# Folding the patch weights of a ViT tower as three fp32r products, with the small loads on SyncE's queue

## Chip, cores and metric

The kernel runs on one core of a Trainium2 chip. The metric is device time in microseconds for one execution; the engines named are TensorE (PE), VectorE (DVE), ScalarE (ACT), GpSimd (POOL) and SyncE (SP, which here only issues transfers).

## The reference

128 images of 3x64x64 are cut into 16 patches of 3x16x16 each, embedded into 192 numbers, put behind a class token, and pass one transformer block. The patch weights are not given directly: they are stored for patches of 32x32 and are first folded with a pseudoinverse, which is the part that changes here.

```python
w = jnp.einsum('po,eco->ecp', pinv, proj_weight.reshape(E, C, oh * ow))   # pinv 256x1024, weights 192x3x1024
...
out = jnp.einsum('bcipjq,ecpq->bije', xp, w) + proj_bias                  # patch embedding, 192 out
...
h = concatenate([cls_tok, h])                                             # 17 tokens
h = h + attn(layernorm(h))                                                # 12 heads of 16
h = h + ffn(layernorm(h))                                                 # 768 hidden, exact gelu
```

All arrays are fp32.

## The kernel before

The program is written by hand: each engine has its own list of instructions, and semaphores tie them. The images go in G = 8 groups of 16 (256 patch tokens a group); each engine's list first has a start (the fold, the class token, embeddings of the first groups) and then a loop over the groups in which attention of group i, the feed-forward part of group i-1 and the embedding of group i+2 are interleaved by hand.

**The fold.** The contraction over the 1,024 old pixels is cut into OC = 8 chunks of 128. SyncE loads a chunk as `wt_s[:, k]` (128x576) and `pinv_s[:, k]` (128x256), lines 234 to 236, then x of group 0, wqkv, spread rows 0 and 1 (class token and patch bias, broadcast to all partitions), x(1), spread rows 2 and 3, x(2). TensorE runs two warm-up products (lines 450 to 452) and then `fold(k)` for each chunk: 2 halves of the new pixels (`ph`) by 2 halves of the 576 columns (`n`), fp32 products of 288 columns into the four banks `fold_ps`, which gather over all chunks. VectorE copies the four banks to `wf` (lines 961 to 964), and TensorE waits for all four (line 457) before it embeds group 0 with `wf`.

**Splits.** Several later products do not use fp32 but fp32r, a type that TensorE takes faster and with fewer bits. An operand is split: the high part is a rounded copy made by ScalarE (an activation Copy into an fp32r tile), the low part is VectorE's or GpSimd's subtraction of the high part from the original. A product is then a sum of products of the parts. In this way wqkv is split at lines 768 to 773 (ScalarE) and 967 to 975 (VectorE), the first feed-forward weights at 787 to 788 (ScalarE) and 1172 to 1178 (GpSimd, in the step i = -2), and x of groups 4 to 7 in `x_high` and `x_low`.

**Behind the fold.** TensorE embeds group 0 (24 records, two for each fp32 product), transposes the normalised class token, embeds group 1 and projects the class token's values, for which it needs the split wqkv (`dve_w`). VectorE's list there: statistics of the class token, the five subtractions of wqkv, the token's normalisation, then the embeddings' bias.

**Small loads.** ScalarE's queue starts with nine small loads (lines 660 to 666): the identity for transposes, two head masks, six pieces of the q and k bias. Its first activation is `first_s` (line 767), a Copy of one column that follows the wait for these nine.

**Dependencies in the group loop that the change touches.** ScalarE splits the feed-forward weights after `wfs` (line 785) and before the first transposed tile `high_1(0)`; GpSimd's part stands before its inverse square root for group 1 and is awaited by TensorE at line 608, in the step i = 1. The probabilities' copies `p_out` are counted by `act_pt`.

## Time and profile before

| | us |
|---|---|
| median of 3 runs | 214.05 |
| lowest and highest of the 3 | 213.91, 215.43 |
| the profiled execution, in all | 215.85 |
| its span, first to last instruction | 214.0 |
| TensorE busy in the span | 201.6 (94%) |
| VectorE, ScalarE, GpSimd busy | 134.2, 103.5, 30.1 |

The profile is one execution. Its times are microseconds from the start of the span unless marked ns. PE is TensorE's products and PEld its weight loads, which overlap them; SPq and ACTq are the queues on which SyncE and ScalarE issue transfers.
### The profile page before, as it was taken

To read this page: it belongs to the slowest core of one execution; us is meant where nothing else is said; L and a number is where in the kernel's file an instruction comes from. 1 tells how busy PE (TensorE), PEld (TensorE's weight loads), DVE (VectorE), ACT (ScalarE), POOL (GpSimd) and SP (SyncE) were. 2 spreads that over 40 slices of the span, in tenths; PEclk is the share of its full clock that TensorE was granted. 3 is DMA by queue.
4 is the path that set the end of the run, shared out by engine and by line. 5 is a ranking of instruction groups with operands and counts; after the bars stand their busy time and mean duration, and the time that the engine had idled before them with its cause. 6 is when DMAs were issued, how large, how long until landed. Compare 5 with 4: busy or idle time off the path is not lost.

```text
span 214.0 us, 6040 instructions
## 1 busy us (share of the span) xinstructions
PE 201.6 (94%) x2453; PEld 183.0 (85%) x2453; DVE 134.2 (63%) x390; ACT 103.5 (48%) x246; POOL 30.1 (14%) x36
## 2 busy tenths in 40 slices
PE   6999899996879999999999999999999898999995
PEld 3777899984668999899989998999899787879894
DVE  1002776985599788948894879487946656575201
ACT  0202042562338942894289418951893486253330
POOL 9100258020013001300130013001300000111000
PEclk9999999998899999999999999999999999999999
DMA  6999781633521362341230123011301121010101
GB/s 181 349 365 273 243 265 42 184 38 57 80 96 40 31 172 67 33 150 37 47 33 0 38 49 30 5 37 44 33 3 37 40 28 12 3 41 0 38 0 55
DMA packets 35963, 17.53 MB, mean 82 GB/s; under 512 B 28256, under 2 KB 33248, under 8 KB 35936
## 3 DMA queue, kind: packets, MB, share of 16 engines
q1 hardware_dynamic: 34464, 14.77, 27.3%
q10 hardware_dynamic: 1472, 2.38, 3.5%
q8 instruction: 19, 0.31, 0.6%
q14 instruction: 8, 0.07, 0.1%
HBM read 13.88 MB, written 3.27 MB: 80 GB/s over the span
## 4 chain that ended last, share of the span: by engine, by line
PE 82%; DVE 9%; ACT 3%; issue 3%; DMA 2%; POOL 0%; SPq 0%; DVEq 0%; ACTq 0%
PE d L296 35%; PE mid L296 26%; PE a_ps L296 8%; PE v L296 4%; PE a_ps L420 3%; PE a_ps L397 3%; PE v L347 2%; DMA pinv_s<-pinvt 2%; PE v L348 1%; DVE st L884 1%; DVE wt_s L926 1%; ACT qZ L695 1%; ACT pT L679 1%; DVE xT L902 1%; DVE ssum L916 1%
## 5 line engine op out<-in xcount | busy, mean ns | idle before, releaser
L1153 POOL TENSOR_TENSOR rstd<-ve,mhalf 128x2 f32<-128x2 f32 (+1 forms) x18 | 12.4, 690 | 165.1 <-DVE ve L888 165.1
L296 PE MATMUL d<-xT,win_s 128*128 128x256 f32 (+1 forms) x210 | 28.1, 287 | 1.1 <-DVE xT L902 0.7
L296 PEld LDWEIGHTS d<-xT,win_s 128*128 128x128 f32 x210 | 25.8, 188 | 2.7 <-DVE xT L902 1.2
L672 ACT ACTIVATE pexp<-ssub 128x272 f32<-128x272 f32 x16 | 6.9, 429 | 34.0 <-DVE ssub L910 34.0
L756 ACT ACTIVATE gl<-d,bin_s 128x256 f32<-128x256 f32 (+1 forms) x42 | 16.8, 484 | 6.2 <-PE d L296 6.1
L296 PE MATMUL d<-w_s,gl 128*128 128x192 f32 x108 | 19.3, 327 | 0.0
L296 PEld LDWEIGHTS d<-w_s,gl 128*128 128x128 f32 x108 | 17.7, 190 | 0.1
L907 DVE TENSOR_REDUCE smax<-mid 128x24 f32<-128x408 f32 x16 | 9.2, 577 | 13.6 <-PE mid L296 13.6
L679 ACT ACTIVATE pT<-a_ps 102x512 f32<-102x512 f32 x15 | 8.9, 597 | 14.6 <-PE a_ps L397 14.6
L296 PE MATMUL a_ps<-vbd,pT 102*32 102x96 f32 x480 | 13.0, 249 | 2.5 <-issue 1.2
L296 PE MATMUL mid<-w_s,gl 128*128 128x192 f32 x84 | 14.9, 327 | 0.0
L296 PEld LDWEIGHTS a_ps<-vbd,pT 102*32 102x32 f32 x480 | 9.8, 109 | 5.3 <-ACT pT L679 2.4
L296 PEld LDWEIGHTS mid<-w_s,gl 128*128 128x128 f32 x84 | 13.5, 190 | 0.1
L963 DVE COPY wf<-mid 128x288 f32<-128x288 f32 x2 | 0.9, 458 | 18.7 <-PE mid L296 18.7
L296 PE MATMUL d<-wfs,x_hi 128*128 128x384 f32 x48 | 11.7, 351 | 0.0
L296 PE MATMUL mid<-wt_s,pinv_s 128*128 128x288 f32 x32 | 11.4, 440 | 0.2 <-DMA pinv_s<-pinvt 0.2
L296 PE MATMUL mid<-xT,wqkv_s 128*128 128x256 f32 (+1 forms) x75 | 10.9, 291 | 0.4 <-DVE ssub L910 0.4
L296 PE MATMUL d<-wout_s,cT 96*128 96x192 f32 x60 | 11.1, 327 | 0.1
L420 PE MATMUL a_ps<-id_s,wt_s 128*96 128x128 f32 x60 | 9.6, 284 | 1.2 <-DVE wt_s L926 1.2
L296 PEld LDWEIGHTS d<-wout_s,cT 96*128 96x128 f32 x60 | 9.9, 190 | 0.4 <-issue 0.4
L916 DVE TENSOR_REDUCE ssum<-pexp 128x24 f32<-128x408 f32 x16 | 9.2, 576 | 1.6 <-ACT pexp L674 1.4
L296 PEld LDWEIGHTS mid<-xT,wqkv_s 128*128 128x128 f32 x75 | 9.5, 189 | 0.8 <-issue 0.8
(136 smaller groups left out, 433.5 us busy)
## 6 DMA issues: line engine op xcount, KB each, us to landing
x_s<-xt SPq DMA_DIRECT2D x6, 768.0 KB, 6.2
wt_s<-wt SPq DMA_DIRECT2D x8, 288.0 KB, 4.4
x_s<-xt ACTq DMA_DIRECT2D x2, 768.0 KB, 5.9
v_dram<-wt_s SPq DMA_DIRECT2D x8, 192.0 KB, 2.0
vbd<-v_dram SPq DMA_DIRECT2D x96, 16.0 KB, 2.1
out_p<-wt_s SPq DMA_DIRECT2D x8, 192.0 KB, 1.9
pinv_s<-pinvt SPq DMA_DIRECT2D x8, 128.0 KB, 5.2
w_s<-w ACTq DMA_DIRECT2D x1, 576.0 KB, 4.0
```

The costliest lines, as they stand in the source:

```text
L296: return pe.matmul(out, lhsT, rhs, start=start, stop=stop)
L347: pe.transpose(turned(bank, 2 * P)[:, 0, cols], xn[:, t, 0:P], id_s[:, :])
L348: return pe.transpose(turned(bank, 2 * P)[0:EB, 1, cols], xn[:, t, P:E], id_s[:, :])
L397: last = pe.transpose(attn_bank(s)[0:HK, (tl * 2 + hf) * P:(tl * 2 + hf + 1) * P], pexp[:, tl, hf * HK:(hf + 1) * HK], id_s[:, :])
L420: last = pe.transpose(attn_bank(s)[0:EH, (hf * 2 + tl) * P:(hf * 2 + tl + 1) * P], cx[:, tl, hf * EH:(hf + 1) * EH], id_s[:, :])
L672: act.activation(pexp[:].rearrange("p t (c k) -> p c t k", c=HSETS)[:, 0:2], ssub[:, 1:5, :].rearrange("p (c t) k -> p c t k", c=2), ACT.E ...
L679: act.activation(pT[:, s % 2].rearrange("p a b q -> p (a b q)"), attn_bank(s)[0:HK, :], ACT.Copy).then_inc(act_pt, 1)
L695: return act.activation(dst, src, ACT.Identity, bias=bqk_s[rows, blk:blk + 1])
L756: last = act.activation(gl[:, c, cols], src[:, m * w:(m + 1) * w], ACT.Gelu, bias=bin_s[:, c:c + 1])
L907: link(dve.tensor_reduce(smax[:].rearrange("p (r h) -> p r h", r=2), sc, AX.X, ALU.max))
L916: link(dve.tensor_reduce(ssum[:], pexp[:].rearrange("p a (h k) -> p (a h) k", k=NT), AX.X, ALU.add))
L1153: pool.tensor_tensor(rstd[:, ln, at:at + n], ve[:, ln, at:at + n], mhalf[:, 0:n], ALU.pow).then_inc(pool_rstd, 1)
```

## The change

The fold is computed as three fp32r products, high x high, low x high and high x low of pinv and weights. ScalarE rounds both tiles of a chunk, VectorE subtracts. The parts lie in four slots each (`FSLOTS`): those of the weights in `wqkv_s` and `win_s`, those of pinv in `x_hi` and `x_lo`, all unused at that time; from chunk 4 on ScalarE and VectorE wait until TensorE is done with the chunk four before (`pe_chunk`). For chunks 0 and 1 TensorE runs all products of one pair of parts before the next pair. Of the four bank copies VectorE keeps three and ScalarE takes the last. The nine small loads are issued by SyncE, behind wqkv. ScalarE's `first_s` is gone, its split of wqkv now follows the fold, and its split of the feed-forward weights stands behind the last q and k copies of group 0; GpSimd's part follows in the step i = 0 behind the second probability copy.

```diff
--- before.py
+++ after.py
@@ -54,6 +54,8 @@
 EPS = 1e-5
 SCALE = DK ** -0.5
 WARM = (512, 256)
+FSLOTS = 4
+NF = C * E // 2
 QKV_COLS = ((E, E + P, E - P), (2 * P, E, P))
 
 
@@ -129,7 +131,11 @@
         wfs = sb("wfs", [P, XC, 2, E], F32R)
         x_hi = sb("x_hi", [P, XC, GT], F32R)
         x_lo = sb("x_lo", [P, XC, GT], F32R)
-        first_s = sb("first_s", [P, 1])
+
+
+        wt_part = [wqkv_s[:],
+                   win_s[:].rearrange("p c n -> p (c n)")[:, 0:FSLOTS * C * E].rearrange("p (r n) -> p r n", r=FSLOTS)]
+        pinv_part = [t[:, 0:FSLOTS] for t in (x_hi, x_lo)]
 
 
         mid = ctx.enter_context(nc.psum_tensor("mid", [P, 3, 512], F32))
@@ -140,6 +146,9 @@
         last_ps = [v_ps[1], d_ps[1], d_ps[3]]
         fold_ps = [s_ps, a_ps, v_ps[0], v_ps[1]]
 
+        def wf_part(n):
+            return wf[:, n // 2].rearrange("p c e -> p (c e)")[:, (n % 2) * NF:(n % 2 + 1) * NF]
+
         def qkv_bank(p, f):
             if f == 2:
                 return v_ps[0] if v_early(p) else d_ps[0 if p else 1]
@@ -190,6 +199,8 @@
             "pe_fold", "pe_embed", "pe_t1", "pe_qk", "pe_v", "pe_s", "pe_pt", "pe_pv", "pe_ct", "pe_o", "pe_t2",
             "pe_f1", "pe_f2"))
         pe_cls_t = sem("pe_cls_t")
+        pe_chunk, act_pinv, act_wt, dve_pinv, dve_wt = map(sem, ("pe_chunk", "act_pinv", "act_wt", "dve_pinv", "dve_wt"))
+        act_fold = sem("act_fold")
         act_wf, dve_wf, act_xh, dve_xl = map(sem, ("act_wf", "dve_wf", "act_xh", "dve_xl"))
 
         act_x1, act_qk, act_exp, act_pt, act_ct, act_x2, act_g, act_w = map(sem, (
@@ -243,6 +254,13 @@
             sp.dma_start(wqkv_raw[:, 0], wqkv[:, 0]).then_inc(wqkv_in, 16)
             sp.dma_start(wqkv_raw[0:EB, 1], wqkv[0:EB, 1]).then_inc(wqkv_in, 16)
             sp.dma_start(wqkv_raw[EB:P, 1], wqkv[EB:P, 2]).then_inc(wqkv_in, 16)
+            sp.dma_start(id_s[:], ident).then_inc(small_in, 16)
+            for r in range(2):
+                sp.dma_start(mask_s[r * HALF:(r + 1) * HALF, :], hmask[0:HALF, 0:HR]).then_inc(small_in, 16)
+            for col, lo, hi, c, frm in ((2, 0, EH, 2, 0), (2, EH, P, 3, 0), (1, 0, EB, 1, P - EH), (1, EB, P, 3, P - EH),
+                                        (0, 0, EH, 0, 0), (0, EH, P, 1, 0)):
+                sp.dma_start(bqk_s[lo:hi, col:col + 1], bqkv[frm:frm + hi - lo, c:c + 1],
+                              allow_slow_non_contiguous=True).then_inc(small_in, 16)
             load_spread((0, 1))
             load_x(1)
             load_spread((2, 3))
@@ -305,13 +323,31 @@
 
             def fold(k):
 
-                pe.wait_ge(w_in[k], 32)
+                def half(ph, a, b, start, stop):
+                    for n in range(2):
+                        last = mm(fold_ps[2 * ph + n][:, 0:NF], pinv_part[a][:, k % FSLOTS, ph * P:(ph + 1) * P],
+                                  wt_part[b][:, k % FSLOTS, n * NF:(n + 1) * NF], start, stop)
+                        if stop:
+                            last.then_inc(pe_fold, 1)
+                    return last
+
+                pe.wait_ge(act_pinv, k + 1)
+                pe.wait_ge(act_wt, k + 1)
+                if k < 2:
+                    for ph in range(2):
+                        half(ph, 0, 0, k == 0, False)
+                pe.wait_ge(dve_pinv, k + 1)
+                if k < 2:
+                    for ph in range(2):
+                        half(ph, 1, 0, False, False)
+                pe.wait_ge(dve_wt, k + 1)
                 for ph in range(2):
-                    for n in range(2):
-                        last = mm(fold_ps[2 * ph + n][:, 0:288], pinv_s[:, k, ph * P:(ph + 1) * P],
-                                  wt_s[:, k, n * 288:(n + 1) * 288], k == 0, k == OC - 1)
-                        if k == OC - 1:
-                            last.then_inc(pe_fold, 1)
+                    if k >= 2:
+                        half(ph, 0, 0, False, False)
+                        half(ph, 1, 0, False, False)
+                    last = half(ph, 0, 1, False, k == OC - 1)
+                if k < OC - 1:
+                    last.then_inc(pe_chunk, 1)
 
             def embed(g, t, bank):
                 if t == 0:
@@ -454,7 +490,8 @@
 
             for k in range(OC):
                 fold(k)
-            pe.wait_ge(dve_fold, 4)
+            pe.wait_ge(dve_fold, 3)
+            pe.wait_ge(act_fold, 1)
 
             def project_group(p, f):
                 pe.wait_ge(act_x1, p + 1)
@@ -657,14 +694,6 @@
 
         @block.scalar
         def _(act):
-            act.dma_start(id_s[:], ident).then_inc(small_in, 16)
-            for r in range(2):
-                act.dma_start(mask_s[r * HALF:(r + 1) * HALF, :], hmask[0:HALF, 0:HR]).then_inc(small_in, 16)
-            for col, lo, hi, c, frm in ((2, 0, EH, 2, 0), (2, EH, P, 3, 0), (1, 0, EB, 1, P - EH), (1, EB, P, 3, P - EH),
-                                        (0, 0, EH, 0, 0), (0, EH, P, 1, 0)):
-                act.dma_start(bqk_s[lo:hi, col:col + 1], bqkv[frm:frm + hi - lo, c:c + 1],
-                              allow_slow_non_contiguous=True).then_inc(small_in, 16)
-
             def exp(s):
                 act.wait_ge(dve_sub, s + 1)
                 if s >= 1:
@@ -763,8 +792,15 @@
                 hidden(ffn_bank(g, f), (2 * f, 2 * f + 1), slice(0, GT))
 
 
+            for k in range(OC):
+                if k >= FSLOTS:
+                    act.wait_ge(pe_chunk, k - FSLOTS + 1)
+                act.wait_ge(w_in[k], 32)
+                act.activation(pinv_part[0][:, k % FSLOTS], pinv_s[:, k], ACT.Copy).then_inc(act_pinv, 1)
+                act.activation(wt_part[0][:, k % FSLOTS], wt_s[:, k], ACT.Copy).then_inc(act_wt, 1)
+            act.wait_ge(pe_fold, 4)
+            act.activation(wf_part(3), fold_ps[3][:, 0:NF], ACT.Copy).then_inc(act_fold, 1)
             act.wait_ge(small_in, 16 * 9)
-            act.activation(first_s[:], mask_s[:, 0:1], ACT.Copy)
             act.wait_ge(wqkv_in, 16 * 3)
             act.activation(wqkv_s[:, 0:2].rearrange("p c (f e) -> p c f e", e=E)[:, :, 0:3:2],
                            wqkv_raw[:].rearrange("p c (f e) -> p c f e", e=E)[:, :, 0:3:2], ACT.Copy)
@@ -784,8 +820,6 @@
             load_x(3)
             act.activation(wfs[:, :, 0].rearrange("p (c ph) e -> p ph c e", ph=2), wf[:], ACT.Copy).then_inc(act_wf, 1)
             act.wait_ge(dve_init, 2)
-            act.wait_ge(win_in, 16 * 3)
-            act.activation(win_s[:, 0:2], win_raw, ACT.Copy).then_inc(act_w, 1)
 
             def high_1(p):
                 act.wait_ge(pe_t1, p + 1)
@@ -812,6 +846,8 @@
             qk_out(0, 1)
             high_1(1)
             qk_out(0, 0)
+            act.wait_ge(win_in, 16 * 3)
+            act.activation(win_s[:, 0:2], win_raw, ACT.Copy).then_inc(act_w, 1)
             load_x(4)
             for i in range(G):
                 prj, emb = i + 1 < G, i + 2 < G
@@ -958,10 +994,18 @@
                 dve.memset(qT[:, r, QT:QW], 0.0)
                 ins = dve.memset(qZ[:, r, ZT:ZW], 0.0)
             ins.then_inc(dve_init, 1)
-            for n in range(4):
+            for k in range(OC):
+                if k >= FSLOTS:
+                    dve.wait_ge(pe_chunk, k - FSLOTS + 1)
+                dve.wait_ge(act_pinv, k + 1)
+                dve.tensor_tensor(pinv_part[1][:, k % FSLOTS], pinv_s[:, k], pinv_part[0][:, k % FSLOTS].bitcast(F32),
+                                  ALU.subtract).then_inc(dve_pinv, 1)
+                dve.wait_ge(act_wt, k + 1)
+                dve.tensor_tensor(wt_part[1][:, k % FSLOTS], wt_s[:, k], wt_part[0][:, k % FSLOTS].bitcast(F32),
+                                  ALU.subtract).then_inc(dve_wt, 1)
+            for n in range(3):
                 dve.wait_ge(pe_fold, n + 1)
-                dve.tensor_copy(wf[:, n // 2].rearrange("p c e -> p (c e)")[:, (n % 2) * 288:(n % 2 + 1) * 288],
-                                fold_ps[n][:, 0:288]).then_inc(dve_fold, 1)
+                dve.tensor_copy(wf_part(n), fold_ps[n][:, 0:NF]).then_inc(dve_fold, 1)
             dve.wait_ge(spread_in[0], 16 * 2)
             stats(lambda t: hcls, 0, 1)
             dve.wait_ge(act_w, 1)
@@ -1169,7 +1213,8 @@
                     inverse_root(0, TILES, ("ln1", a))
                     pool.tensor_tensor(hb_s[:, a % 4], h_s[:, a % 2], bout_s.unsqueeze(1).to_broadcast([P, TILES, E]),
                                        ALU.add).then_inc(pool_hb, 1)
-                if a == 0:
+                if i == 0:
+                    pool.wait_ge(act_pt, 2)
                     pool.wait_ge(act_w, 2)
                     for n in range(4):
                         at = slice(n * E, (n + 1) * E)
```

## Rows read from the trace of the kernel before

**Rows 1.** The page: granted clock in 40 slices, and the chain's shares by engine.

```profile
PEclk9999999998899999999999999999999999999999
...
PE 82%; DVE 9%; ACT 3%; issue 3%; DMA 2%; POOL 0%; SPq 0%; DVEq 0%; ACTq 0%
```

**Rows 2.** Chain that ended last, in order: start us, us, what; the fold.

```profile
4.50 1.33 PE mid L296 x2
5.83 0.96 PE a_ps L296 x2
6.79 0.77 PE mid L296 x2
7.56 0.48 PE v L296 x2
...
21.14 0.50 PE v L296 x2
```

**Rows 3.** Timeline, TensorE: start us, us, engine, line, operation, count.

```profile
1.45 2.88 PE L296 MATMUL d<-cT 96*96 96x512 f32 x4 [1.45 <-DVE cT L955]
...
34.99 0.94 PE L296 MATMUL d<-xT,wqkv_s 128*128 128x288 f32 x5
```

**Rows 4.** The chain again, fp32r products of 288 and of 256 columns.

```profile
35.27 0.66 PE d L296 x5
...
86.75 1.19 PE mid L296 x10
```

**Rows 5.** Groups by line and form over the whole span: count, busy us, mean ns.

```profile
L990 DVE TENSOR_TENSOR x_lo<-x_s,x_hi 128x768 fp32r<-128x768 f32 x8 | 7.4, 922 | 0.0
...
L901 DVE TENSOR_TENSOR xT<-v,xT 128x256 fp32r<-128x256 f32 x14 | 5.9, 422 | 5.0 <-ACT xT L750 4.7
...
L769 ACT ACTIVATE wqkv_s<-wqkv_raw 128x768 fp32r<-128x768 f32 x1 | 0.8, 843 | 8.2 <-DMA wqkv_raw<-wqkv 8.2
...
L772 ACT ACTIVATE wqkv_s<-wqkv_raw 128x256 fp32r<-128x256 f32 x1 | 0.4, 400 | 0.0
```

**Rows 6.** Timeline, queues of ScalarE and SyncE and ScalarE itself, 2 to 19 us.

```profile
2.41 3.36 ACTq L665 DMA_DIRECT2D bqk_s<-bqkv  x6
...
5.80 1.28 ACT L767 ACT_TABLE_LOAD   x1 [5.80 <-issue]
...
8.54 0.43 SPq L236 DMA_DIRECT2D pinv_s<-pinvt  x1
...
11.21 0.59 SPq L239 DMA_DIRECT2D spread<-cls  x1
...
18.78 0.84 ACT L769 ACTIVATE wqkv_s<-wqkv_raw 128x768 fp32r<-128x768 f32 x1 [8.17 <-DMA wqkv_raw<-wqkv]
```

**Rows 7.** DMA issues by line: count, KB each, median us to landing.

```profile
pinv_s<-pinvt SPq DMA_DIRECT2D x8, 128.0 KB, 5.2
...
spread<-bv SPq DMA_DIRECT2D x1, 96.0 KB, 10.0
```

**Rows 8.** Timeline, 22 to 25 us: VectorE and TensorE behind the fold.

```profile
22.18 4.17 PE L296 MATMUL d<-wf,x_s 128*128 128x192 f32 x24 [0.55 <-DVE wf L963]
...
22.71 1.01 DVE L969 TENSOR_TENSOR wqkv_s<-wqkv_raw,wqkv_s 128x384 fp32r<-128x384 f32 x2
...
24.59 0.37 DVE L894 TENSOR_SCALAR xn<-spread,mv,rstd 128x192 f32<-128x192 f32 x1
```

**Rows 9.** Timeline, 29 to 61 us: what stands around the moved weight split.

```profile
29.55 1.47 ACT L788 ACTIVATE win_s<-wt_s 128x1536 fp32r<-128x1536 f32 x1
...
37.53 0.27 PE L347 MATMUL d<-id_s,xn 128*128 128x128 f32 x1
...
43.57 0.43 ACT L672 ACTIVATE pexp<-ssub 128x272 f32<-128x272 f32 x1 [2.87 <-DVE ssub L910]
...
60.56 0.70 POOL L1153 TENSOR_TENSOR rstd<-ve,mhalf 128x2 f32<-128x2 f32 x1 [16.38 <-DVE ve L888]
```

**Rows 10.** Busy time by stretch: PE, PEld, DVE, ACT, POOL, granted clock, DMA share, GB/s.

```profile
52.00:55.00 3.00, 3.00 (x84) 2.25 (x76) 0.00 (x0) 0.00 (x0) 0.00 (x0) 0.50 0.31 28
```

## Prediction

> **What bounds the kernel now.** I read the page's busy shares and slices first, then the chain that ended last over its first 60 us, then the timeline of the same stretch engine by engine, then groups of instructions by form for the prices. The page's chain gives TensorE 82% of the span [rows 1]: over most of the kernel a microsecond is worth something only if it is taken from TensorE's own stream or from a wait of it. The change touches the start. There the chain waits for the first chunk until 4.50 us, and then holds nothing but the 32 fp32 products of the fold, until 21.64 us (21.14 + 0.50; call this end T) [rows 2]. TensorE starts the embedding at 22.18 us [rows 8], behind the copy of the last bank. In steady state a product of 288 columns takes 0.48 us, and the reader is to see that the first ones do not: 1.33, 0.96 and 0.77 us, then 0.48 [rows 2]. 0.96 is twice 0.48, so these ran at 1.2 GHz and not at 2.4, although the page's line of the granted clock starts at its top there [rows 1]. The rise lies at about 7.2 us: the third product, 0.77 long, is part one and part the other. The four cost 1.33 + 0.96 + 0.77 + 0.48 = 3.54 us where 4 x 0.48 = 1.92 is the full-clock price, so the low clock and the first fill cost 1.6 us. TensorE's first work was the warm-up, 1.45 to 4.33 us [rows 3], so the rise came 5.8 us after the first work and 2.7 us after the fold's start.
>
> **The products.** Removed: 32 products at 0.48 us, 15.5 us. Added: 96 products of 288 columns in fp32r (8 chunks, two halves of pinv, two column halves, three products). The nearest row is the same form, fp32r on both sides, 128x128 stationary, 288 columns moving: five take 0.66 us, so 0.133 each, weight loads included [rows 3, 4]. 96 x 0.133 = 12.8 us. That is 2.7 us less. A second row agrees: ten of 256 columns take 1.19 us [rows 4], which by columns is 0.134 for 288. The low bound of the price is the columns alone at 2.4 GHz, 0.120, hence 11.5 us; no row makes it dearer at full clock.
>
> **The later start.** Products can't begin when chunk 0 lands but when ScalarE has rounded both of its tiles. ScalarE's copy of 128x256 takes 0.40 us, and 128x576 lies between 0.40 (256) and 0.84 (768), by columns 0.68 [rows 5]. Together 1.07 us, less some 0.1 of overlap, so from 4.50 to about 5.5 us: TensorE starts 1.0 us later than now. ScalarE's table load (1.28 us) ran at 5.80, right behind its DMA issues, the last six of which took from 2.41 to 5.77 [rows 6]; with the issues gone it runs at about 0.8 us and is over before the chunk. Had the issues stayed, the first copy would wait until 7.1 us; that cover is what the moved loads buy. VectorE's subtractions: 0.42 us for 128x256 and some 0.74 for 128x576, by columns between 0.42 (256) and 0.92 (768) [rows 5]. For chunk 0 they end near 5.9 and 6.6 us; TensorE has the four high products from 5.5 and the four low-times-high ones behind them, so it doesn't wait. A later chunk costs ScalarE 1.1 us and VectorE 1.2, TensorE 12 x 0.133 = 1.6, and the last chunk is issued at 8.5 and lands 5.2 us later, at 13.7 [rows 6, 7]; from 4.5 on that is 1.3 us for a chunk. Split by 15.6, it is needed near 17. So after the start TensorE is the bound and both splits are hidden; if that cover were gone (VectorE twice as slow) each chunk would cost 0.8 us more.
>
> **The clock.** New is a pause of TensorE between the warm-up's end at 4.33 and 5.5 us, where now 0.17 us lie. The rise may come at 7.2 us as before, or 2.7 us after the new start (8.2), or as long after the start as it now comes after the warm-up's first product, 5.8 us (11.3). Each microsecond at the low clock costs half of one: 0.85, 1.35 or 2.9 us. I take the middle of the last two, 9.8 us and 2.15 us of cost, since the pause breaks what was nearly unbroken work. The present cost by the same rule is (7.2 - 4.5)/2 = 1.35 us, so this step gives back 0.8 us. A second stretch at the low clock, 0.50 from 52 to 55 us, lies behind the idle time of pv and its transfers [rows 10]; so idle time of about a microsecond is not free here. The Trainium skill ("TensorE: Matmul & The Clock Gate", section What's actually happening) says that the low clock is the default state and that activity releases it; by it the pause speaks against the change, and the rise would be the late one, 11.3 us, which is rival (b).
>
> **The end of the fold.** Now the last banks end 0.48 us apart, and the fourth copy costs 0.54 us between T and TensorE's next product [rows 2, 8]. After, banks 0 and 1 stop about 0.9 and 0.8 us before T, banks 2 and 3 together at its end. Each copy takes less than those 0.54 us. VectorE's three end at about T + 0.5 and ScalarE's one, in parallel, no later. No change: 0.5 us.
>
> **What moves behind T.** In the kernel before, ScalarE rounds wqkv under the fold, from 18.78 us: 0.84 for the large copy, 0.40 and less for the two others [rows 5, 6], 1.4 in all. In the changed one this follows its bank copy: T + 0.45 + 1.4 = T + 1.85. VectorE's subtractions and the class token's normalisation took from 22.71 to 24.96 us, 2.25 [rows 8], so they end at T + 4.1, where they ended at T + 3.3. TensorE comes to the class token's transposes behind 24 embedding records, at 26.35 us or T + 4.7 [rows 8]. Slack shrinks from 1.4 to 0.6 us, and nothing is added. If one more microsecond arose there, 0.4 of it would reach TensorE.
>
> **SyncE's queue.** Nine issues go in front of spread 0 and 1, x(1), spread 2 and 3, x(2). On ScalarE's queue six took 3.36 us [rows 6], so nine take 5.0. SyncE issues spread 0 at 11.21 now [rows 6], so then at 16.2, x(1) at about 17.3 and x(2) at 18.8, and is free at 19.2 us, before it waits for the fold. The last bias load has a low bound of nothing beyond its issue, 16.2, the chunks' 5.2 us give 21.4, and the slowest row of the queue, 10.0 us, gives 26.2 [rows 7]. The 10.0 was behind x(1), and wqkv, in use at 18.78, shared the queue with x(1), which is now issued behind it. I take a landing near 20 for the bias and the spread rows, in time for a T of about 21. x(1) is needed from T + 4.9 on and x(2) two embeddings of 2 us later; issued 5 us later than now, behind a queue that is nearly empty, they have room.
>
> **The feed-forward weight split.** ScalarE's copy (1.47 us) goes from 29.55 us to behind the last copy of qT. ScalarE's next work there is the exponential at 43.57, in front of which it was idle for 2.87 us, from 40.70, waiting for VectorE [rows 9]. Hidden, with 1.4 us left. GpSimd's four subtractions stood in front of the inverse root of group 1. Even so TensorE takes that group's transposes at 37.53 us without a wait in front [rows 9], so freeing GpSimd gives nothing. In their new place, behind the second probability copy, GpSimd has been idle for 16.38 us up to 60.56 [rows 9]. Zero; the bounds are the 1.47 us of the copy less its cover of 2.87, nothing, and for a gain the wait that TensorE doesn't have, nothing too.
>
> **The sum.** Later start +1.0, products -2.7, clock +0.8, the rest 0: -0.9 us. T falls from 21.64 to about 20.8. The profiled execution took 215.85 us in all, 214.0 of it span, 1.8 above the median 214.05. So it was one of the slower executions (the three runs reach from 213.91 to 215.43), and a run with an earlier rise and no low stretch at 52 us has less to gain. I take -0.8 on the median: **213.3 us**.
>
> **The rivals.**
> (a) The rise stays where it was or comes soon after: 1.0 - 2.7 - 0.5 = -2.2 us, and with the cheapest price of a product, 1.3 less, -3.5: 211.9 to 210.5 us. For it: the warm-up is unchanged. Against: the pause.
> (b) The pause costs all of it: rise at 11.3 us or later, cost 2.9 to 3.3 against 1.35, sum -0.2 to +0.3: 213.9 to 214.3 us, no change.
> (c) Slower: the small loads, now last in SyncE's queue ahead of spread, land late, and ScalarE waits in front of wqkv. From a landing S, TensorE's transposes can begin at S + 1.4 + 2.25 = S + 3.65; now they begin at 26.35. So from S = 22.7 us on the kernel is slower by S - 22.7. With the slowest row of that queue S is 26.2: +3.5, 217.5 us. Against: that 10.0 was behind x(1).
> (d) The clock doesn't rise in the fold: 5.5 + 25.6 = 31.1 us, +9.5, 223.5 us. Against: the fp32r stretch at 35 us ran at full clock, densely packed [rows 4].
> (e) The splits pace the fold (VectorE at 2 us for a chunk): 5.5 + 8 x 2.0 + 0.5 = 22.0, +0.4 us, 214.4.
>
> **How the numbers follow.** Forecast (-0.3 to -1.7 us) 0.47; (a) 0.18; (b) 0.22; (c) 0.06 of which half is over 1%; (d) 0.03; (e) 0.04. A hundredth, 2.14 us, is about what a measurement here can tell. Over 1% faster needs T under 19.5 us, so (a) alone: 0.18. Over 1% slower: half of (c), (d), and a little of an unlucky low stretch: 0.07. Within: 0.75. The range runs from 211.6, just beyond (a) at the row's own price, to 215.0, which takes in (b), (e) and a small (c).
>
> **What would show it.** ScalarE's first copy at about 4.5 us and TensorE's first fold product near 5.5; fp32r products at 0.133 us, 0.27 before the rise; the rise between 8 and 11.5 us; TensorE's last fold product near 20.8; its next 0.5 us later; the class token's transposes without a wait; ScalarE's wqkv copies right behind its bank copy and not behind a transfer. The forecast is wrong if the rise is outside that stretch, if TensorE waits between chunks, or if the first copy of wqkv waits for a small load.

## The result and the profile after

| | before | changed |
|---|---|---|
| median of the timed executions | 214.42 us (213.91 to 215.43) | 220.82 us (220.49 to 222.17) |
| ratio, 95% interval | | 1.0284 (1.0244 to 1.0323) |
| profiled execution, its span | 215.85 us, 214.0 | 222.17 us, 220.4 |
| TensorE busy | | 203.7 us, 92% |

A ratio, here and below, leaves out the executions that took over 1.5% more than the fastest one of the same kernel.

The change makes the kernel 2.8% slower, 6.4 us, where 213.3 us was forecast and "slower" had a chance of 0.07. The page of the changed kernel, the lines that answer to [rows 1]:

```profile
PEclk9999999997559999999999999999999999999999
...
PE 81%; DVE 8%; issue 4%; ACT 3%; DMA 1%; POOL 0%; SPq 0%; DVEq 0%
```

The granted clock is low in three slices, from 50 to 66 us, where before two were a little lower. The chain of the changed kernel in order of time (start us, us, what) answers to [rows 2], and goes on to where the two kernels stop drifting apart:

```profile
5.32 0.58 PE mid L314
5.89 0.24 PE a_ps L314
...
11.17 0.24 PE v L314
...
11.61 0.14 PE a_ps L314
...
20.19 1.27 DVE wf L1008 x3
...
21.63 4.14 PE d L314 x24
...
45.64 2.15 PE d L314 x12
47.79 5.36 issue
...
53.15 1.51 PE a_ps L314 x32
...
72.83 0.80 PE a_ps L314 x32
```

The same places in the chain of the kernel before, with the numbers of its own lines:

```profile
46.21 2.15 PE d L296 x12
48.36 1.20 issue
...
49.56 0.87 PE a_ps L296 x32
...
66.48 0.80 PE a_ps L296 x32
```

Subtract place by place. The embedding starts at 21.63 us instead of 22.18 [rows 8], 0.55 earlier, and the last embedding product before the wait ends 0.57 earlier (47.79 against 48.36). So the fold did gain. Then TensorE stands for 5.36 us instead of 1.20, in front of the first 32 products that apply the probabilities to v, called pv(0) from here on: it starts at 53.15 instead of 49.56, 3.59 later. Between there and the later group of the same form (72.83 and 66.48) the distance grows from 16.92 to 19.68 us, another 2.76. From there to the end of the span it is 147.57 us after and 147.52 before. The loss is 3.59 + 2.76 = 6.35 us, all of it between 47 and 73 us, in a part of the kernel whose code the diff doesn't touch.

**What TensorE waited for.** pv(0) needs `vbd`, the block-diagonal copy of v that SyncE builds through HBM: store the class token's values, wait until they have landed, issue 6 copies, store v, wait, issue 12 copies. The timeline, queues of SyncE and ScalarE, after:

```profile
19.36 0.64 SPq L243 DMA_DIRECT2D x_s<-xt  x1
...
30.43 0.34 SPq L288 DMA_DIRECT2D vcls_dram<-vcls  x1
35.73 4.36 SPq L293 DMA_DIRECT2D vbd<-vcls_dram  x6
...
38.94 0.34 ACTq L818 DMA_DIRECT2D x_s<-xt  x1
...
40.13 0.58 SPq L271 DMA_DIRECT2D v_dram<-wt_s  x1
44.29 6.85 SPq L278 DMA_DIRECT2D vbd<-v_dram  x12
```

and before:

```profile
31.01 0.35 SPq L270 DMA_DIRECT2D vcls_dram<-vcls  x1
33.75 3.73 SPq L275 DMA_DIRECT2D vbd<-vcls_dram  x6
38.31 0.39 SPq L253 DMA_DIRECT2D v_dram<-wt_s  x1
...
39.00 0.33 ACTq L782 DMA_DIRECT2D x_s<-xt  x1
...
41.03 6.85 SPq L260 DMA_DIRECT2D vbd<-v_dram  x12
```

Each issue of copies marks the landing of the store in front of it. The reader is to see two things. First, the class token's store leaves earlier (30.43 against 31.01) and takes 5.3 us to land instead of 2.7; SyncE is therefore busy with the 6 copies until 40.09 us, and the v store leaves at 40.13 instead of 38.31. Second, the order across the queues has turned over: ScalarE's load of x(4), 768 KB, left 0.69 us behind the v store before and now leaves 1.19 us ahead of it, and the v store takes 4.2 us to land instead of 2.7. That is 1.82 + 1.44 = 3.26 of the 3.59 us. The transfer engines in these stretches, after (us, busy of PE, PEld, DVE, ACT, POOL, granted clock, DMA share, GB/s):

```profile
16.00:18.00 2.00, 2.00 (x18) 2.00 (x17) 0.50 (x1) 0.00 (x0) 0.00 (x0) 1.00 0.44 62
26.00:28.00 2.00, 2.00 (x15) 1.95 (x15) 1.67 (x8) 0.35 (x3) 0.59 (x1) 1.00 1.00 406
30.00:32.00 2.00, 2.00 (x15) 2.00 (x14) 1.90 (x8) 0.00 (x0) 0.00 (x0) 1.00 1.05 212
32.00:34.00 2.00, 2.00 (x15) 1.98 (x15) 0.64 (x4) 0.65 (x2) 1.66 (x2) 1.00 1.00 386
54.00:66.00 12.00, 10.56 (x128) 8.60 (x118) 4.92 (x12) 2.67 (x9) 3.85 (x4) 0.50 0.38 83
```

and before:

```profile
16.00:18.00 2.00, 2.00 (x10) 1.58 (x9) 0.00 (x0) 0.00 (x0) 0.00 (x0) 1.00 1.04 223
26.00:28.00 2.00, 2.00 (x15) 1.98 (x14) 1.37 (x5) 0.27 (x2) 0.00 (x0) 1.00 0.43 118
...
32.00:34.00 2.00, 2.00 (x16) 1.98 (x15) 1.01 (x4) 0.65 (x2) 2.00 (x4) 1.00 0.34 132
54.00:66.00 12.00, 9.81 (x148) 8.29 (x140) 9.34 (x27) 5.34 (x17) 1.93 (x3) 0.96 0.34 79
```

SyncE's nine extra issues empty the transfer engines at 16 to 18 us, while they run, and the large loads behind them (x(1), x(2), the feed-forward weights, then x(3) on the other queue) fill them without a break through 34 us, over the landing of the class token's store. The last rows show the second cost: after the long wait TensorE runs at 0.50 of its clock, the 1.2 GHz level, from 54 to 66 us.

What that costs can be read from the distance between the start of pv(0) and the end of the span. In the seven profiles of runs below in which the granted clock stays at its top in that stretch it is 162.9 to 163.1 us; in the kernel before it is 164.4, and in the changed kernel 167.3. So the kernel before already pays 1.4 us for its low stretch, and the changed one 4.2; the difference is the 2.76 us above.

### The profile page after: what moved, and what is told of

The parts are those of the page before. It is cut to its first block, busy times and chain, and to the rows that moved or that the text cites. A ratio compares the mean times of both kernels' runs of the same rounds, so it can differ in the third digit from the quotient of the medians.

```text
span 220.4 us, 6159 instructions
## 1 busy us (share of the span) xinstructions
PE 203.7 (92%) x2485; PEld 188.7 (86%) x2485; DVE 142.1 (64%) x405; ACT 111.6 (51%) x262; POOL 29.9 (14%) x36
## 4 chain that ended last, share of the span: by engine, by line
PE 81%; DVE 8%; issue 4%; ACT 3%; DMA 1%; POOL 0%; SPq 0%; DVEq 0%
PE d L314 35%; PE mid L314 25%; PE a_ps L314 7%; PE v L314 3%; PE a_ps L456 3%; PE a_ps L433 3%; PE v L383 2%; PE v L384 1%; DMA pinv_s<-pinvt 1%; DVE st L920 1%; DVE wt_s L962 1%; ACT qZ L724 1%; ACT pT L708 1%; DVE ssum L952 1%; DVE wf L1008 1%
## 5 line engine op out<-in xcount | busy, mean ns | idle before, releaser
L701 ACT ACTIVATE pexp<-ssub 128x272 f32<-128x272 f32 x16 | 6.9, 429 | 32.3 <-DVE ssub L946 32.2
L314 PE MATMUL a_ps<-vbd,pT 102*32 102x96 f32 x480 | 13.7, 257 | 6.5 <-issue 5.4
L314 PEld LDWEIGHTS a_ps<-vbd,pT 102*32 102x32 f32 x480 | 10.3, 113 | 9.3 <-issue 6.4
L314 PE MATMUL d<-wout_s,cT 96*128 96x192 f32 x60 | 12.4, 354 | 0.0
L962 DVE TENSOR_TENSOR wt_s<-a_ps,rinv 128x384 f32<-128x384 f32 x15 | 8.3, 552 | 6.1 <-PE a_ps L314 6.0
L314 PEld LDWEIGHTS d<-wout_s,cT 96*128 96x128 f32 x60 | 11.0, 208 | 0.2 <-issue 0.2
L433 PE MATMUL a_ps<-id_s,pexp 128*102 128x128 f32 x60 | 9.6, 284 | 0.9 <-ACT cTc L718 0.3
```

Source lines behind the costliest of these rows:

```text
L314: return pe.matmul(out, lhsT, rhs, start=start, stop=stop)
L433: last = pe.transpose(attn_bank(s)[0:HK, (tl * 2 + hf) * P:(tl * 2 + hf + 1) * P], pexp[:, tl, hf * HK:(hf + 1) * HK], id_s[:, :])
L701: act.activation(pexp[:].rearrange("p t (c k) -> p c t k", c=HSETS)[:, 0:2], ssub[:, 1:5, :].rearrange("p (c t) k -> p c t k", c=2), ACT.E ...
L962: dve.tensor_tensor(cx.rearrange("p a (h d) -> p (a h) d", d=DK), attn_bank(s)[:, 0:2 * E].rearrange("p (h d) -> p h d", d=DK), rinv[:].un ...
```

## The experiments

All change only what is named; "changed" is the kernel after the change. Every ratio is to the kernel before, run on the same chip, whose median was 214.4 to 217.6 us from chip to chip. The columns come from each kernel's profiled execution: embedding start; us from issue to landing of the class token's store and of the first v store; TensorE's wait in front of pv(0) and pv(0)'s start; the mean granted clock. The profiled execution is one, and not always near the median.

| kernel | ratio (95%) | embed | class store | v store | wait | pv(0) | clock |
|---|---|---|---|---|---|---|---|
| before | 1 | 22.18 | 2.7 | 2.7 | 1.20 | 49.56 | 0.992 |
| changed | 1.0284 (1.0244 to 1.0323) | 21.63 | 5.3 | 4.2 | 5.36 | 53.15 | 0.969 |
| small_behind_x2 | 1.0236 (1.0168 to 1.0304) | 20.45 | 2.1 | 2.0 | 0.66 | 56.91 | 0.984 |
| small_on_scalar | 1.0041 (0.9991 to 1.0090) | 23.92 | 2.7 | 2.0 | 0.65 | 50.75 | 1.000 |
| before_small_on_sync | 1.0058 (1.0021 to 1.0094) | 21.95 | 5.3 | 2.0 | none | 52.35 | 0.992 |
| x4_late | 1.0116 (1.0053 to 1.0178) | 20.73 | 5.8 | 2.2 | 4.17 | 51.09 | 0.984 |
| x4_after_v | 1.0153 (1.0118 to 1.0188) | 20.79 | 5.5 | 2.2 | 2.46 | 49.43 | 0.976 |
| v_stores_first | 1.0023 (0.9964 to 1.0082) | 21.38 | 1.5 | 2.0 | 2.17 | 49.72 | 0.992 |
| before_x4_first | 1.0167 (1.0125 to 1.0209) | 22.56 | 2.4 | 4.4 | 1.74 | 50.49 | 0.992 |
| before_x4_after_v | 0.9989 (0.9961 to 1.0016) | 22.33 | 2.9 | 2.7 | 0.94 | 49.44 | 0.984 |
| id_first_rest_last | 1.0247 (1.0164 to 1.0331) | 21.04 | 4.4 | 4.9 | 4.78 | 52.00 | 0.969 |
| small_between_copies | none given | 20.82 | 4.9 | 4.9 | 5.18 | 52.19 | 0.969 |
| busy_while_waiting | 1.0101 (1.0052 to 1.0150) | 21.53 | 5.8 | 5.8 | 1.56, the rest filled | 54.09 | 0.977 |
| between_and_x4_late | 1.0105 (1.0066 to 1.0144) | 21.84 | 2.7 | 2.0 | 1.77 | 49.81 | 0.984 |
| between_and_stores_first | 1.0079 (1.0049 to 1.0110) | 21.29 | 1.5 | 2.1 | 1.61 | 49.10 | 0.984 |
| between_x4_late_split_back | 1.0100 (1.0067 to 1.0132) | 20.43 | 5.1 | 2.8 | 1.61 | 51.76 | 0.992 |
| between_x4_after_v | 1.0064 (1.0024 to 1.0103) | 20.84 | 5.0 | 2.2 | 2.59 | 49.61 | 0.976 |
| between_all_after_v | 0.9897 (0.9859 to 0.9935) | 21.92 | 1.6 | 2.0 | 0.86 | 48.97 | 1.000 |
| the same again | 0.9810 (0.9768 to 0.9851) | 21.24 | 1.5 | 2.0 | 0.75 | 48.20 | 1.000 |
| before_all_after_v | 0.9886 (0.9820 to 0.9953) | 23.25 | 1.5 | 2.8 | 1.23 | 50.84 | 1.000 |

### Where the small loads stand

The first three kernels move only the nine small loads. small_behind_x2 puts them behind x(2) on SyncE's queue:

```diff
+            load_spread((0, 1))
+            load_x(1)
+            load_spread((2, 3))
+            load_x(2)
             sp.dma_start(id_s[:], ident).then_inc(small_in, 16)
...
-            load_spread((0, 1))
-            load_x(1)
-            load_spread((2, 3))
-            load_x(2)
```

> The changed kernel with the nine small loads issued by SyncE behind x(2) and no longer ahead of spread 0. Theory Q (queue): in the changed kernel the nine issues hold the large loads back while the transfer engines run half empty from 16 to 20 us; x(1), x(2) and the feed-forward weights then collide with the store of vcls (5.2 us to land instead of 2.7) and the whole v chain on SyncE is late, so that TensorE waits 5.4 us in front of pv(s0). Q expects here: transfer engines full through 20 us, the vcls store landing in about 3 us, the wait in front of pv(s0) down to about 1.5 us, and 213 to 214.5 us in all. Rival M (moved weight split or the fold's own products disturb the start of the loop): no change, 220 to 221 us. Rival X (only x(4), issued ahead of the v store, delays the v chain): 219 us or more.

Its ratio is 1.0236, but the loss lies elsewhere. ScalarE's row behind the bank copy:

```profile
28.54 0.84 ACT L805 ACTIVATE wqkv_s<-wqkv_raw 128x768 fp32r<-128x768 f32 x1 [8.18 <-DMA bqk_s<-bqkv]
```

```profile
PE d L383 <- DVE xn L930: 7.2, 1, 7.2
```

The first fence is the timeline, the second the waits of TensorE (line, releaser: us in all, times, longest). This is rival (c) in full: the last bias load lands at 28.5 us, and TensorE waits 7.2 us for the class token. By the prediction's sum, landing + 3.65, the transposes begin at 32.2; they began at 31.83. In exchange the class token's store lands in 2.1 us, the v store in 2.0, and the wait for v is 0.66. So in the changed kernel the small loads were not what TensorE waited for, and its loss is another one. The 213 to 214.5 us that were expected here did not come.

small_on_scalar takes them back to the front of ScalarE's queue, with the fold as changed:

```diff
-            sp.dma_start(id_s[:], ident).then_inc(small_in, 16)
...
         def _(act):
+            act.dma_start(id_s[:], ident).then_inc(small_in, 16)
...
```

> The changed kernel with the nine small loads on ScalarE's queue as in the kernel before: the fold in fp32r alone, its first copy waiting for the issues and the table load until about 7.1 us. Q expects the v chain as in the kernel before (vcls store landed in about 2.7 us, wait in front of pv(s0) 1 to 2 us); the fold ends 1 to 1.5 us later than in the changed kernel, at about 21.3 to 21.7 us; 214 to 215 us in all. M expects 220 us or more, since fold and moved split are there as before.

```profile
5.78 1.28 ACT L800 ACT_TABLE_LOAD   x1 [5.78 <-issue]
7.07 0.42 ACT L800 ACTIVATE x_hi<-pinv_s 128x256 fp32r<-128x256 f32 x1
```

In ScalarE's timeline the first copy starts at 7.07 us, as the prediction said it would without the move (7.1), and the embedding starts 2.3 us later than in the changed kernel. Yet the kernel is 2.4% faster than the changed one. It has the fp32r fold and the moved feed-forward split, so neither makes the loss by itself. But it undoes two things at once: SyncE's queue is as before, and the fold ends late again. before_small_on_sync is the counterpart, the old fold with the nine loads in SyncE's queue (the diff of the change cut to those two places).

> The kernel before with nothing changed but the nine small loads, issued by SyncE behind wqkv. Q expects most of the loss with the fold left in fp32: transfer engines half empty at 16 to 20 us, the vcls store landing in 4 to 5 us, TensorE's wait in front of pv(s0) 3 to 5 us, the clock down behind it, 217 to 221 us. M expects no change from the kernel before, 214 us.

Its class token's store takes 5.3 us, as in the changed kernel, with no change to the fold at all: the nine issues on SyncE are enough for that. But its x(4) leaves behind the v store, which lands in 2.0 us, and it loses only 0.6%. The wait of 3 to 5 us in front of pv(0) that was expected did not come. TensorE waits earlier instead, in the timeline of ScalarE and TensorE:

```profile
32.81 1.48 ACT L788 ACTIVATE win_s<-wt_s 128x1536 fp32r<-128x1536 f32 x1 [3.37 <-DMA wt_s<-win]
...
40.33 0.33 PE L354 MATMUL d<-id_s,xn 128*128 128x128 f32 x1 [1.85 <-DVE xn L894]
```

The feed-forward weights are late as well. ScalarE, which has their split in its old place, stands still for 3.37 us, and its issue of x(4) comes at 42.00 us, behind the v store at 41.30. The changed kernel has moved that split away and has its x(4) out at 38.94. So what it has beyond this kernel is the turned order, and besides the nine issues the moved split may be what let x(4) go first; no run puts the split back and leaves x(4) where it was.

### Where x(4) is loaded

x4_late holds x(4) back until the first v store has landed; x4_after_v, issued later, places it behind the second probability copy:

```diff
-            load_x(4)
             for i in range(G):
...
                     exp(s0)
+                    act.wait_ge(v_stored, 16)
+                    load_x(4)
```

```diff
-            load_x(4)
             for i in range(G):
...
                     p_out(s1)
+                    load_x(4)
                     c_out(s0)
```

> The changed kernel with one load moved: x(4), issued by ScalarE at 38.9 us and so ahead of the store of v at 40.1, now waits until that store has landed. Q says that x(4) is one link of the late chain: the v store lands in some 2.7 us instead of 4.1, the wait in front of pv(s0) falls from 5.4 to about 4 us, 218.5 to 219.5 us. X says it is the whole: the wait falls to 1.5 us and the time to 214 us. M says 220.5 us.

> The changed kernel with x(4) issued by ScalarE behind its second probability copy, when all of v is placed; nothing else moved. Theory O: the wait of 5.4 us was x(4) in front of the v store plus x(4) on top of the v transfers; v store in 2.2 us, last v transfer in 2 us, wait near 2 us, 1.5 to 3% below the changed kernel's own time, at 1.000 to 1.010 of the kernel before. Theory Q (the nine small loads on SyncE): the vcls store still lands in 5 us, so the chain stays late and the ratio stays above 1.01.

In both, the v store lands in 2.2 us instead of 4.2, and 1.3 to 1.7% comes back (of the two theories, the one that left the nine loads out put x4_after_v at 1.000 to 1.010, the other above 1.01, and 1.0153 came). The rest stays, since the class token's store is as late as ever (5.8 and 5.5 us).

before_x4_first makes the turned order alone, in the kernel before, by issuing x(4) from SyncE just ahead of the v store, and before_x4_after_v makes the opposite move there:

```diff
+            load_x(4)
             place_v(0)
...
             qk_out(0, 0)
-            load_x(4)
```

> The kernel before with one load moved: x(4) is issued by SyncE just ahead of the first v store instead of by ScalarE, where it came 0.7 us behind that store. Revised theory O (order): wherever the time was about 220, x(4) had been issued ahead of the v store (38.9 before 40.1 us in the changed kernel, 38.4 before 38.8 and ahead of 38.9 in the two runs with the small loads moved away), and the store then took 4.1 to 4.9 us to land instead of 2.7; with the low clock behind the longer wait that makes most of the loss. O expects here a v store of 4 us or more, a wait in front of pv(s0) of 3 us or more and 217 to 220 us, with fp32 fold and small loads as they were. Rival Q (the nine loads on SyncE make the loss): no change.

> The kernel before with x(4) moved in the same way. If x(4) on top of the v transfers costs the kernel before something too, its wait of 1.2 us in front of pv(s0) goes and it gets 0.5 to 2 us faster; if not, the same time. It is the baseline for the next run.

The timeline of before_x4_first, SyncE's queue:

```profile
37.52 0.59 SPq L232 DMA_DIRECT2D x_s<-xt  x1
38.70 0.39 SPq L253 DMA_DIRECT2D v_dram<-wt_s  x1
43.14 5.77 SPq L260 DMA_DIRECT2D vbd<-v_dram  x12
```

With nothing else changed the v store takes 4.4 us instead of 2.7, and the kernel is 1.7% slower. This shows the second of the two delays by itself. Its profiled execution is the fastest of the five, 216.59 us, with a wait of 1.74 us where 3 or more were expected and pv(0) 0.93 us later than before. The other four took 218.46 to 219.02 at mean clocks of 0.976 and 0.984 (0.992 in the profiled one), so a large part of the 1.7% goes with the low clock. The opposite move is worth nothing measurable (0.9989), since x(4) was behind the store already.

### The stores ahead of every large load

v_stores_first adds to x4_late that x(3) and the late weights are issued only when the class token's values are ready, so its store leaves at the same time as they do:

```diff
             act.wait_ge(dve_w, 1)
-            for dst, src in ((wout_s[:], wout), (bin_s[:], bin_), (w2_s[:], w2)):
-                act.dma_start(dst, src).then_inc(late_in, 16)
...
-            load_x(3)
             act.activation(wfs[:, :, 0].rearrange("p (c ph) e -> p ph c e", ph=2), wf[:], ACT.Copy).then_inc(act_wf, 1)
+            act.wait_ge(dve_cls_val, 1)
+            load_x(3)
+            for dst, src in ((wout_s[:], wout), (bin_s[:], bin_), (w2_s[:], w2)):
+                act.dma_start(dst, src).then_inc(late_in, 16)
```

> The changed kernel with ScalarE's large loads (x(3) and the late weights) issued only once the class token's values are there for their store, and x(4) once the v store has landed. The nine small loads stay where the change put them. Theory Q: the two stores of the v chain land late because large loads stand in front of them in the transfer engines; expects both stores to land in 2 to 3.5 us, the wait in front of pv(s0) near 2.5 us, and 216 to 218 us, below the 219.4 of the run that moved x(4) alone. Rival S (SyncE's own issue time, not the traffic, is what makes the chain late): no gain over that run.

```profile
30.18 0.34 SPq L288 DMA_DIRECT2D vcls_dram<-vcls  x1
31.71 3.73 SPq L293 DMA_DIRECT2D vbd<-vcls_dram  x6
37.52 0.39 SPq L271 DMA_DIRECT2D v_dram<-wt_s  x1
39.54 5.75 SPq L278 DMA_DIRECT2D vbd<-v_dram  x12
...
42.83 0.37 ACTq L816 DMA_DIRECT2D x_s<-xt  x1
```

Both stores are now quick (1.5 and 2.0 us), and the ratio is 1.0023: the loss is gone, within the interval, with the nine loads still on SyncE's queue. The timeline also shows why it isn't a gain. The 12 copies are all issued by 45.29 us, but pv(0) starts at 49.72, 4.43 us later: x(4), issued at 42.83, lies on top of them. In between_all_after_v below, with both stores as quick and x(4) issued behind the copies, this distance is 3.0 to 3.1 us. The prediction had nothing on this third place where the same transfer does harm.

### The clock, by itself

busy_while_waiting gives TensorE five products of 512 columns to do in front of its wait for v:

```diff
                 pe.wait_ge(act_pt, s + 1)
+                if s == 0:
+                    for _ in range(5):
+                        mm(a_ps[0:EH, 0:512], cT[:, 0, 0, 0:EH], cT[:, 0].rearrange("p h t -> p (h t)")[:, 0:512], True, True)
```

> The changed kernel plus five warm-up products (fp32, 512 columns, 4.3 us in all at full clock, into a bank that is free then) in front of TensorE's wait for the placed v; their results are thrown away. It takes none of the wait away and measures what the low clock behind it costs. If the wait of 5.4 us costs time twice, once itself and once through the clock (0.50 from 53 to 66 us), the clock stays at its top there and the time falls by 2.5 to 4 us, to about 217 to 218 us beside 220.8. If the clock's part is only hidden time, no change.

Ratio 1.0101 (1.0052 to 1.0150), against 1.0284: v is as late as before (the v store takes 5.8 us in the profile), and about 1.8% comes back. The profiled execution is the longest of the ten: a wait of 1.56 us is left behind the five products, pv(0) starts at 54.09, and the clock falls behind it all the same. Another took 221.81 us with the same mean clock, 0.977; six took 216.62 to 217.52 us, all with a mean clock of 1.000. The kernel is one and the same, so some 4.5 us go with the low clock (whether v was equally late in the six isn't known, since they weren't profiled). In the profiled one pv(0) to the end is 166.0 us against 163.0 at full clock, so 3.0 us of it are the clock alone. By this the low clock is a cost beside the wait, and it can be avoided, but not reliably.

### The small loads between ScalarE's copies

A third place for the nine loads was tried, to empty SyncE's queue without holding up the first split: on ScalarE's queue, one issue behind each copy of chunks 4 to 7, which waits for TensorE there anyway, the rest behind the last. id_first_rest_last keeps only the identity on SyncE ahead of the spread rows, the other eight behind x(2). In both the waits are moved to the first readers; this is the diff of small_between_copies:

```diff
+                for load in small[k - FSLOTS:k - FSLOTS + 1 if k < OC - 1 else len(small)] if k >= FSLOTS else ():
+                    load()
...
-            act.wait_ge(small_in, 16 * 9)
             act.wait_ge(wqkv_in, 16 * 3)
...
+            act.wait_ge(small_in, 16 * 8)
             high_1(0)
```

> The changed kernel with the identity alone behind wqkv on SyncE's queue, with a semaphore of its own, and the other eight small loads behind x(2); ScalarE waits for these in front of its first use of a bias and not in front of wqkv. In the run with all nine behind x(2) they landed at 28.5 us and TensorE waited 7.2 us for the class token. Q expects that wait gone, the transfer engines full through 20 us, the vcls store in under 3 us, and the whole gain of the fold, 0.5 to 1.5 us below the kernel before, 213 to 215 us on this scale. If the eight late ones are still missing at 32 us, the q and k copies wait and it is 217 us.

> The changed kernel with the nine small loads issued by ScalarE, one behind its copies of each of chunks 4 to 6 and six behind those of chunk 7, where it has nothing else to do until the fold ends; SyncE's queue is as in the kernel before, and the waits for the small loads stand at their first use. Q expects no gap of the transfer engines at 16 to 20 us, both stores of the v chain in under 3 us, fold as early as in the changed kernel, and 213 to 215 us. If ScalarE's issues hold its copies back, the fold ends up to 0.5 us later.

Neither is enough alone. id_first_rest_last has 1.0247, and the order of x(4) and the v store is turned in it as well (38.39 and 38.79). small_between_copies took 221.03, 221.45 and 220.24 us, and once 213.19, with the mean clock 0.969 in the first three and 1.000 in the last; no ratio is given. In its profile (221.03) x(4) leaves at 38.17 and the v store at 38.90, and TensorE waits 5.18 us. Whether the order was the old one in the execution of 213.19 can't be seen, since it wasn't profiled.

Both were expected to have the class token's store in under 3 us and 213 to 215 us in all, and missed that. The transfer engines have no gap in them at 16 to 20 us (their share is 0.93 to 1.11), and still the store took 4.4 and 4.9 us; in two kernels below with the same queue it took 5.0 and 5.1. Only between_and_x4_late, where the fold ended latest of these five and the store left at 30.64 us and not between 29.25 and 29.85, had it in 2.7. The embedding starts there at 21.84 us, and in before_small_on_sync, whose store took 5.3 us, at 21.95. So the gap that the nine issues make is enough for a late store, but it isn't needed: where the fold ends earlier still, the store is late without it. What clears its way is issuing x(3) and the late weights behind it: 1.5 to 1.6 us in all five profiles that do so.

Then the same with the moves of the section before: with x4_late, with v_stores_first, with x4_after_v, and with x4_late and the feed-forward split back in its old places on ScalarE and GpSimd.

> The changed kernel with the small loads between ScalarE's copies (that run: 220.6 us in three executions and 213.2 in one) and x(4) held back until the v store has landed. O expects the v store in about 2.2 us, the wait in front of pv(s0) at about 2 us, every execution of the fast kind, and a time 0.5 to 2 us below the kernel before, from a fold that ends some 1.4 us earlier. Q, whose gap of the transfer engines was already gone in that run, expects 220 us.

> As the run before, and ScalarE's other large loads (x(3), late weights) issued only when the class token's values are ready. O and the queue together: both stores land in about 2 us, the wait in front of pv(s0) shrinks to 1.5 us or less; 1 to 3 us below the kernel before. If x(3) then comes late for its embedding at 38 us, the gain of the first is lost.

> Small loads between ScalarE's copies and x(4) behind all of v. O: no wait of more than 1 us in front of pv(s0), clock at its top, ratio 0.985 to 0.995 to the kernel before, and below before_x4_after_v by the fold's gain of some 1 us. If the v chain is bound by its own transfers (values, store, twelve issues), the wait only grows by what the fold gives, and the ratio to before_x4_after_v is 1.00.

> The kernel with small loads between the copies and x(4) late, with the feed-forward weight split put back where the kernel before has it (ScalarE behind wfs, GpSimd ahead of the inverse root of group 1). It measures the moved split alone. My step said zero either way: same time within 0.5 us. If ScalarE's wait for these weights is late now (they landed 7.9 to 9.1 us behind their issue in the changed kernel), it holds back the first transposed tile and the time rises by 1 us or more.

1.0105, 1.0079 and 1.0064, where all three were expected to be faster than the kernel before. Each still has one fault, x(4) on top of the copies in the first two, the class token's store at 5.0 us in the third, a wait of 1.6 to 2.6 us, and a stretch at the low clock. The one with the split put back has 1.0100 (1.0067 to 1.0132) beside 1.0105, so with x(4) held back the moved split is worth nothing measurable in time. The two profiles are not alike, though. With the split back ScalarE waits 2.77 us for the feed-forward weights, TensorE stands for 1.9 us at 38 us, as in before_small_on_sync, and pv(0) starts 1.95 us later; and then the clock stays at its top behind pv(0), which makes up for it.

### All three at once

between_all_after_v has the small loads between the copies, x(3) and the late weights behind the class token's store, and x(4) behind the second probability copy (the diffs above together). before_all_after_v is the old fp32 fold with the two moves of large loads only.

> As the run before, and x(3) with the late weights issued only when the class token's values are ready, so that no large load lies in front of either store: vcls store in 1.5 to 2 us. O expects the same as the run before or 0.5 us less, since v store and its issues are set by the values of group 0 and not by the class token's once these are early.

> The faster version again, on the same chip as the run before: fp32r fold, small loads between ScalarE's copies, large loads reordered. Theory R: the same time as that run. Theory F: 0.5 to 1.5 us below it, ratio 0.987 to 0.993 to the kernel before.

> The kernel before, fold in fp32 and small loads on ScalarE's queue as they were, with the large loads reordered: x(3) and the late weights behind the class token's values, x(4) behind all of v. Theory R (the reorder is the gain): vcls store in 1.5 us instead of 2.7, wait in front of pv(s0) 0.5 us or none, 212 to 213 us, ratio 0.990. Theory F (the fold is worth its microsecond once the stores don't hold it): 214 to 215 us, ratio 0.995 to 1.000, and the run beside it about 1 us below.

The chain of the second of them, with its ratio of 0.9810:

```profile
21.24 4.14 PE d L308 x24
...
45.30 2.15 PE d L308 x12
47.45 0.75 issue
48.20 0.87 PE a_ps L308 x32
```

The wait is 0.75 us and the clock 1.000. This version beats the kernel before on both chips on which it ran, and by its ratio the changed one too. It differs from between_and_stores_first (1.0079) only in the place of x(4), and from between_x4_after_v (1.0064, same chip) only in the late issue of x(3) and the late weights, so it takes both moves. On one of the chips it took 213.01 us (6 executions, 212.81 to 213.56, all at full clock). before_all_after_v took 214.13 to 215.79 there, median 214.94, in the four of its six executions at full clock. So with v's chain out of the way the fp32r fold and its small loads are worth 1.9 us, or 0.9810 / 0.9886, 0.8%, by the ratios.

What the order of the large loads is worth to the kernel before is less plain. The ratio says 1.1%, but on that chip only two of the kernel before's eleven executions ran at full clock, 214.76 and 215.62 us, and these are no slower than the four of before_all_after_v. So what is seen is fewer low stretches there, and not shorter work; the 212 to 213 us by which the order alone would have been the gain did not come.

## Why the prediction was wrong, step by step

**Start, right.** ScalarE's timeline after, with the rows that the prediction named:

```profile
0.74 1.28 ACT L799 ACT_TABLE_LOAD   x1 [0.74 <-PEq L1259]
4.18 0.42 ACT L799 ACTIVATE x_hi<-pinv_s 128x256 fp32r<-128x256 f32 x1 [2.16 <-DMA pinv_s<-pinvt]
4.50 0.67 ACT L800 ACTIVATE wqkv_s<-wt_s 128x576 fp32r<-128x576 f32 x1
...
21.12 0.41 ACT L802 ACTIVATE wf<-v 128x288 f32<-128x288 f32 x1 [5.40 <-PE v L314]
21.42 0.83 ACT L805 ACTIVATE wqkv_s<-wqkv_raw 128x768 fp32r<-128x768 f32 x1
...
39.99 1.48 ACT L850 ACTIVATE win_s<-wt_s 128x1536 fp32r<-128x1536 f32 x1
```

The table load is over long before the first copy at 4.18, the copies take 0.42 and 0.67 us (0.40 and 0.68 forecast), TensorE's first product starts at 5.32 (5.5), and it waits between no two chunks. The copies of wqkv follow the bank copy at once.

**The price of a product, right; the clock, in the range but late.** From 5.32 to the fold's last product, 21.08 (its row starts at 20.79 and is 0.29 long), are 15.76 us. The low clock lasts to about 11.5, where the chain's rows fall from 0.24 to 0.14; half of those 6.2 us is its cost, 3.1. The other 12.7 us over 96 products make 0.132 us each, and 0.133 was forecast. The step said 9.8 us for the rise and 2.15 of cost: 1 us too little here, rival (b)'s figure. In x4_after_v the last product of 0.24 starts at 8.98. The Trainium skill ("TensorE: Matmul & The Clock Gate", section What's actually happening) says that the number of slow products differs from run to run of one kernel, and these two traces, of kernels that are the same up to there, agree. T was to fall by 0.9 us and fell by 0.56. Over 14 profiled kernels with the new fold and no small loads in front of it the embedding starts between 20.43 and 21.92, 21.14 in the mean; over five with the old fold between 21.95 and 23.25, 22.45 in the mean. So the fold's own gain is about 1.3 us, and the sum of the first three steps (0.9 forecast) held.

**The end of the fold and the class token, right.** 21.08 to 21.63 is 0.55 us (0.5). TensorE takes the class token's transposes without a wait.

**"SyncE's queue", the step that failed.** Its times of issue were right (spread at 15.84, x(2) at 19.36; 16.2 and 18.8 forecast). What it made of them was not: x(1) and x(2), "issued 5 us later than now, behind a queue that is nearly empty, they have room". It looked only for their own readers and not for what is issued behind them on the same transfer engines. That is the class token's store, which took 5.3 us instead of 2.7, and by SyncE's in-order stream the v store. before_small_on_sync shows the late class token's store with the nine loads alone. small_on_scalar shows its absence, but with the fold's early end gone too; where at most one of the nine stood in front of the large loads and the fold ended early, the store was late in four profiles of five (4.4 to 5.1 us). So the step also left out what an earlier end of the fold does to the stores by itself.

**A step that was missing.** The prediction followed what is moved and not what comes earlier with it. ScalarE's issues of x(3) and x(4), on which it had no word, follow TensorE's progress, and the fold's gain keeps them early (x(3) at 27.43, before at 28.00), while the v store waits for SyncE. Before, the store led by 0.69 us in the timeline above; it then came 1.82 us later and the load 0.06 earlier, and the order was turned over. before_x4_first prices it: 1.7%. The Trainium skill ("DMA: Bandwidth & Descriptors", section Issuing engines are not separate DMA queues) says that transfers of all issuing engines run on the same 16 DMA engines and interleave; the v store, 2.0 to 2.8 us alone and 4.2 to 5.8 us with x(4) ahead of it on another queue, agrees.

**The low clock behind a wait.** The prediction read 0.50 from 52 to 55 us in the kernel before [rows 10] and said that idle time of a microsecond isn't free. It didn't turn this into a price for a rival. It was 2.76 us of the 6.35: 4.2 us in the changed kernel against 1.4 before.

**The rivals.** (c), 0.06, and (d), 0.03, were the ones that made the kernel clearly slower. The mechanism of (c) did not occur; small_behind_x2 shows that its arithmetic was sound. (a), (d) and (e) did not occur either. Of (b) the late rise occurred, and not its time. The feed-forward split, zero: its copy at 39.99 is hidden, as forecast, and with x(4) held back the time is the same with the split in either place. That it did nothing to the order of x(4) and the v store is not shown.

**What stays open.** How the lateness of v and the low clock share the loss in the executions that weren't profiled. Why the clock falls after one wait and not after another: in its profile before_x4_after_v waited 0.94 us and ran at 0.50 behind it, and before_all_after_v waited 1.23 us and stayed at full clock, while other executions of both did the opposite (mean clocks from 0.976 to 1.000). between_x4_late_split_back waited 1.61 us in front of pv(0) and kept the full clock, between_and_stores_first waited as long and did not. Whether x(4) would have gone ahead of the v store in the changed kernel with the feed-forward split in its old place. And what the order of the large loads is worth to the kernel before where it runs at full clock anyway.

## What to carry to other kernels

When issues are moved into a queue, follow not only the moved transfers and their readers but every store and load issued later on any queue, down to the first engine that waits for one of them. Look for pairs of issues on two engines that lie within a microsecond of each other, here a 192 KB store and a 768 KB load: a shift upstream can turn their order, and then the small one waits for the large one. Where that order matters, write it into the program, by the place of the issue or by a wait, and price a new wait of TensorE with the low clock behind it.
